# Decoder layer on one core: x3's norm and split inside the last attention batches, three expert chunks in token halves

## Chip, core and metric

One core of a Trainium2 chip runs the whole layer in one launch. The metric is the device time of that launch in microseconds; less is better.

## The reference

x is 8 sequences of 112 tokens by 256. Three blocks, each added to its input:

```
x = x + recurrent_block(layernorm(x))             # scan, then an FFN of 1024
x = x + cross_attention(layernorm(x), ctx, mask)  # 16 heads of 16, 375 keys
x = x + experts(layernorm(x))                     # 8 experts, all used, F = 1024
# experts, for each e:
g = x3 @ w_gate[e];  u = x3 @ w_up[e];  h = silu(g) * u
out += (h @ w_down[e]) * cw[:, e]
cw = softmax(x3 @ w_router) * softmax(10 * (x3 @ w_gating)), scaled to sum 1
```

## The kernel before

Each engine runs a list written out by hand and waits on counting semaphores. Tokens stand in two halves of 448 (sequences 0 to 3 and 4 to 7). Matrix products of the experts are in fp32r with both factors split in a high and a low part: three matmuls for one (`three_passes`, line 1177 for gate and up, line 1473 for down).

**Attention** runs over batches b = 0 to 7, `attend(b)` on every engine. TensorE makes the scores of two heads (`pair`, L1295) and VectorE takes their row maxima (`row_max`, L949). `turn_max` (L1302) turns the maxima, ScalarE copies them out (`max_out`), GpSimd makes `weighed` of them (`weigh_rows`, L479). TensorE makes the transposed scores (`products`, L1311) and adds mask and maxima (`biases`, L1321), ScalarE takes the exponentials (`exps`, L668). `weighted` (L1337) multiplies by the values, ScalarE copies this out (`weighted_out`, L673), `turn_o` (L1346) turns it back. VectorE divides (`output`, L960 to L965) and GpSimd adds to `xs` (`add_attention`); for the last batch VectorE does (`last_added`). weighted(b, 1), turn_o(b) and output(b) come in batch b + 1.

**x3** is the layer norm of `xs` ahead of the experts: `statistics` (bn_stats, bn_aggr and a TENSOR_SCALAR), `rsqrt` on GpSimd, `normalize` (L791). It is done in three parts, sequences 0 to 3, 4 to 6 and 7. TensorE turns it (`turn`, L1133), ScalarE copies it out (`turn_out`, L597 or L600), VectorE splits it (`split_x3`: cast L1021 and subtraction L1023).

**Experts.** The hidden size is cut in 8 chunks of 128. For chunk n TensorE does `gate_up(e, n, 0)` and `gate_up(e, n, 1)` (12 matmuls each) and the down product of chunk n - 1 (`expert_down`, 12). ScalarE applies Silu (L731), VectorE multiplies, casts and subtracts (`hidden`, L1052, L1056, L1058). Weights are loaded into `raw` in half experts by SP, cast on ScalarE three chunks ahead (`split_high`, L685), and their low part is made on GpSimd (`split_low`, L543); the ring has four slots. split_high(1, 0) comes behind silu(0, 5) and ahead of silu(0, 6) on ScalarE. gate_up(e, n, 0) waits for w_lo of its chunk and the Silu of the chunk before.

The routing weights `cw` come from `gates` (L1441) and a softmax on VectorE; eight transposes (L1523) turn them, ScalarE copies (`weights_out`, L740), SP writes them to DRAM and reads them back to all partitions (`cwb`, L399), and only behind that, in SP's queue, load expert 1.

## Time and profile before

| | us |
|---|---|
| median of 3 runs | 779.55 |
| lowest, highest | 777.76, 797.62 |
| the profiled execution | 783.77 |
| its span, first to last instruction | 782.0 |
| TensorE busy in the span | 724.5 |
| VectorE busy | 393.8 |
| GpSimd busy | 290.9 |
| ScalarE busy | 234.6 |

The trace belongs to the one profiled execution. Its times count from the first instruction. A row of a timeline gives start, duration, engine, line, operation, output and inputs, and in brackets the idle time of the engine ahead of it and what ended that. Matmuls are pipelined, so that a row's durations overlap the next row's.

### The profile page before, as it was taken

To read this page: it belongs to the slowest core of one execution; us is meant where nothing else is said; L and a number is where in the kernel's file an instruction comes from. 1 tells how busy PE (TensorE), PEld (TensorE's weight loads), DVE (VectorE), ACT (ScalarE), POOL (GpSimd) and SP (SyncE) were. 2 spreads that over 40 slices of the span, in tenths; PEclk is the share of its full clock that TensorE was granted. 3 is DMA by queue.
4 is the path that set the end of the run, shared out by engine and by line. 5 is a ranking of instruction groups with operands and counts; after the bars stand their busy time and mean duration, and the time that the engine had idled before them with its cause. 6 is when DMAs were issued, how large, how long until landed. Compare 5 with 4: busy or idle time off the path is not lost.

```text
span 782.0 us, 11249 instructions
## 1 busy us (share of the span) xinstructions
PE 724.5 (93%) x4176; PEld 635.0 (81%) x4176; DVE 393.8 (50%) x702; ACT 234.6 (30%) x428; POOL 290.9 (37%) x323
## 2 busy tenths in 40 slices
PE   4869987999999967999999999999999999999996
PEld 2549865678788746999999999999999999999995
DVE  3793436366666765434434534534534534444445
ACT  2215322244444533322222223223222223222210
POOL 2444423144455441233433433433423424424411
PEclk9999988799999977999999999999999999999999
DMA  8453014066754100720220220220220220220001
GB/s 231 119 179 102 29 65 116 30 168 191 182 151 129 46 2 0 270 83 0 81 81 0 80 80 0 80 80 0 80 80 0 80 80 1 80 81 0 0 0 47
DMA packets 41426, 60.72 MB, mean 78 GB/s; under 512 B 9549, under 2 KB 30925, under 8 KB 41010
## 3 DMA queue, kind: packets, MB, share of 16 engines
q1 hardware_dynamic: 41394, 60.30, 25.8%
q8 instruction: 19, 0.31, 0.2%
q14 instruction: 13, 0.11, 0.0%
HBM read 51.35 MB, written 8.94 MB: 77 GB/s over the span
## 4 chain that ended last, share of the span: by engine, by line
PE 82%; DVE 9%; DMA 3%; issue 2%; ACT 2%; POOL 1%; SPq 1%; DVEq 0%; ACTq 0%
PE bank L1177 44%; PE bank L1473 19%; PE bank L1295 3%; PE bank L1337 3%; DMA rowv<-rows 2%; PE bank L1311 2%; PE bank L1200 2%; PE bank L1249 2%; DVE x L791 2%; PE bank L1321 1%; PE bank L1210 1%; ACT prob L668 1%; PE bank L1219 1%; PE bank L1165 1%; DVE osum L962 1%
## 5 line engine op out<-in xcount | busy, mean ns | idle before, releaser
L1177 PE MATMUL bank<-qhl,whi 128*128 128x448 f32 x1024 | 293.8, 368 | 2.9 <-DVE qhl L1023 2.9
L543 POOL TENSOR_TENSOR wlo<-raw,whi 128x256 fp32r<-128x256 f32 x192 | 140.3, 759 | 288.3 <-ACT whi L685 288.3
L1177 PEld LDWEIGHTS bank<-qhl,whi 128*128 128x128 f32 x1024 | 193.9, 190 | 18.9 <-issue 3.6
L1052 DVE TENSOR_TENSOR hid<-bank,sg 128x896 f32<-128x896 f32 x64 | 69.8, 1091 | 256.7 <-PE bank L1177 238.7
L1177 PE MATMUL bank<-qhl,wlo 128*128 128x448 f32 x512 | 188.2, 368 | 0.0
L685 ACT ACTIVATE whi<-raw 128x256 fp32r<-128x256 f32 x192 | 66.1, 407 | 234.4 <-PE bank L1473 234.4
L1177 PEld LDWEIGHTS bank<-qhl,wlo 128*128 128x128 f32 x512 | 97.0, 190 | 7.8
L1473 PE MATMUL bank<-hhi,whi 128*128 128x448 f32 x252 | 92.2, 366 | 0.0
L1473 PE MATMUL bank<-hlo,whi 128*128 128x448 f32 x252 | 92.0, 365 | 0.0
L1473 PE MATMUL bank<-hhi,wlo 128*128 128x448 f32 x252 | 92.0, 365 | 0.0
L731 ACT ACTIVATE sg<-bank 128x896 f32<-128x896 f32 x64 | 58.9, 920 | 99.7 <-PE bank L1177 99.7
L949 DVE CUSTOM_DVE_ANT_0 scored<-bank,mbias 112x375 f32<-112x375 f32 x128 | 65.0, 545 | 34.4 <-PE bank L1295 32.1
L1058 DVE TENSOR_TENSOR hlo<-hid,hhi 128x896 fp32r<-128x896 f32 x64 | 69.9, 1093 | 2.2
L479 POOL TENSOR_TENSOR weighed<-smaxT,consts 120x448 fp32r<-120x448 f32 x32 | 29.2, 933 | 76.9 <-ACT smaxT L660 76.9
L668 ACT ACTIVATE prob<-bank 125x896 f32<-125x896 f32 x48 | 42.4, 917 | 38.0 <-PE bank L1321 38.0
L1056 DVE CAST hhi<-hid 128x896 fp32r<-128x896 f32 x64 | 49.5, 774 | 2.2
L1473 PEld LDWEIGHTS bank<-hhi,whi 128*128 128x128 f32 x252 | 47.3, 188 | 3.8
L1473 PEld LDWEIGHTS bank<-hhi,wlo 128*128 128x128 f32 x252 | 47.3, 188 | 3.7
L1473 PEld LDWEIGHTS bank<-hlo,whi 128*128 128x128 f32 x252 | 47.3, 188 | 3.7
L1295 PE MATMUL bank<-keys,qm 96*112 96x376 f32 x128 | 41.6, 393 | 8.1 <-issue 3.9
L1295 PEld LDWEIGHTS bank<-keys,qm 96*112 96x112 f32 x128 | 21.4, 184 | 20.1 <-issue 9.4
L1311 PE MATMUL bank<-qm,keys 96*125 96x224 f32 x192 | 32.2, 291 | 1.4 <-ACT prob L668 1.0
(163 smaller groups left out, 794.1 us busy)
## 6 DMA issues: line engine op xcount, KB each, us to landing
keys<-k_dram SPq DMA_DIRECT2D x48, 188.0 KB, 3.3
raw<-gate SPq DMA_DIRECT2D x16, 512.0 KB, 4.4
raw<-up SPq DMA_DIRECT2D x16, 512.0 KB, 5.4
raw<-down SPq DMA_DIRECT2D x16, 512.0 KB, 6.3
k_dram<-khl SPq DMA_DIRECT2D x16, 376.0 KB, 3.0
cwb<-cw_dram SPq DMA_DIRECT2D x1, 3584.0 KB, 12.8
qm<-q_dram SPq DMA_DIRECT2D x48, 56.0 KB, 3.0
wsq<-square SPq DMA_DIRECT2D x4, 512.0 KB, 16.0
```

The costliest lines, as they stand in the source:

```text
L543: ins = pool.tensor_tensor(chunk(wlo, n % RING, what), raw_chunk(n // 4, n % 4, what), chunk(whi, n % RING, what).bitcast(F32), ALU.subtract)
L668: act.activation(prob[:, k, t, :].rearrange("p (g t) -> p g t", g=2), bank[0:KT, 2 + 2 * (u % 2):4 + 2 * (u % 2), 0:HG * S], ACT.Exp).then ...
L685: ins = act.activation(chunk(whi, n % RING, what), raw_chunk(n // 4, n % 4, what), ACT.Copy)
L731: act.activation(sg[:, n % 2, :].rearrange("p (h t) -> p h t", h=2), pair(0), ACT.Silu)\
L949: dve.tensor_tensor_reduce(out=scored[:, i, :], in0=bank[0:S, i, 0:SK], in1=mbias[0:S, b % 2, 0:SK].bitcast(F32), scale=1.0, scalar=3 * MA ...
L1052: dve.tensor_tensor(hid[:, :].rearrange("p (h t) -> p h t", h=2), pair(2), sg[:, n % 2, :].rearrange("p (h t) -> p h t", h=2), ALU.mult).t ...
L1056: dve.tensor_copy(hhi[:, n % 2, :], hid[:, :]).then_inc(hhi_ready, 1)
L1058: dve.tensor_tensor(hlo[:, n % 2, :], hid[:, :], hhi[:, n % 2, :].bitcast(F32), ALU.subtract).then_inc(h_split, 1)
L1177: last = mm(o, w, m, start=i == 0, stop=i == n - 1)
L1295: mm(bank[0:S, i, 0:SK + 1], qm[b % 2][0:PR, h // 2, i, :], keys[b % 2][0:PR, h // 2, :], start=True, stop=True).then_inc(s_done, 1)
L1311: mm(bank[0:KT, 2 + 2 * (u % 2) + n // 2, n % 2 * 2 * S:(n % 2 + 1) * 2 * S], keys[b % 2][0:PR, p, t * KT:(t + 1) * KT], qm[b % 2][0:PR, p ...
L1473: ins = mm(bank[:, 4 + 2 * m + h, 0:HALF], w[:, ms], a[:, n % 2, half(h)], start=n == 0 and i == 0, stop=n == NF - 1 and i == 2)
```

## The change

- Layer norm of the first four sequences: `sums3` takes the statistics of one sequence in each of batches 2 to 6, `var3(0)` and the rsqrt follow in batch 5, `ln3(0)` in batch 6 between output(5) and row_max(6, 10). The two turns of x3's first half are done in batch 6, one bank each; `split_x3(0)` comes in batch 7 behind output(6).
- `output` has two operations in place of three; the second reads PSUM, `some` and `orec`.
- The expert weights' chunks 0 and 1 are split in batches 3 and 4, chunk 2 in batch 7.
- Gate and up of chunks 0, 1 and 2 are done in token halves. `early(n, j)` does the first half: four of them in batch 7's list on TensorE, two behind it. `late(n, j)` does the second half once x3's second half is there. `down_half(n, h)` does down of chunks 0 and 1 by halves. `silu0`, `silu1`, `hidden0` and `hidden1` are the matching steps on ScalarE and VectorE. `hidden1` is as `hidden0` for the second half, with g_done, u_done, h_float and h_split for its semaphores.
- The softmax of the router comes behind hidden0(1) and split_x3(1), and its second part behind hidden1(2). The turns of `cw` move from chunk 1 to chunk 4 of expert 0. split_high(0, 3) comes behind silu1(2) and the two Exps on ScalarE.
- `sg`, `hid` and `hhi` lie at other addresses.

```
-TB = ((0, 1), (6, 7), (4, 5), (2, 3), (6, 7), (6,), (6,), (0, 1), (7, 1))
+TB = ((0, 1), (6, 7), (4, 5), (2, 3), (6, 7), (6,), (6,), (7,), (7,), (3, 5))
+EB, LB = ((1, 7), (0, 2), (1, 7)), ((1, 3), (0, 2), (1, 3))
+AHEAD = len(EB)
...
-                if b == B - 1:
+                else:
+                    split_low(0, 2)
+                weigh_rows(b, 1)
+                if b in (3, 4):
+                    split_low(0, b - 3)
+                if b == BH + 1:
                     rsqrt(3, 0)
-                weigh_rows(b, 1)
...
             rsqrt(3, 1, LN3_PARTS[1])
-            for n in range(LEAD):
-                split_low(0, n)
             rsqrt(3, 2, LN3_PARTS[2])
...
                     value_out(b + 1, 1)
                 else:
-                    split_high(0, 0)
+                    act.wait_ge(k_done, KB * B)
+                    split_high(0, 2)
                 exps(b, 2)
                 if one_more:
                     value_out(b + 1, 2)
                 if two_more:
                     key_high(b + 2, 0)
+                elif one_more:
+                    turn_out(7, x3T[:, 0, half(0)])
                 max_out(b, 1)
-                if not one_more:
-                    split_high(0, 1)
-                    turn_out(7, x3T[:, :, half(0)])
                 exps(b, 3)
+                if one_more and not two_more:
+                    turn_out(8, x3T[:, 1, half(0)])
                 exps(b, 4)
-                if not one_more:
-                    split_high(0, 2)
+                if b in (3, 4):
+                    split_high(0, b - 3)
                 exps(b, 5)
...
+            def silu0(n):
+                act.wait_ge(g0_done, n + 1)
+                ge(act, h0_float, n - 1)
+                act.activation(sg[:, n % 2, half(0)], bank[:, EB[n][0], 0:HALF], ACT.Silu).then_inc(silu0_ready, 1)
+            def silu1(n):
+                act.wait_ge(g_done, n + 1)
+                if n == 2:
+                    at(act, h_float, 1)
+                act.activation(sg[:, n % 2, half(1)], bank[:, LB[n][0], 0:HALF], ACT.Silu).then_inc(silu_ready, 1)
+            silu0(0)
             weighted_out(B - 1)
-            turn_out(8, x3T[:, :, half(1)])
+            silu0(1)
+            silu0(2)
+            turn_out(9, x3T[:, :, half(1)])
+            for n in range(AHEAD):
+                silu1(n)
...
             def expert(e, more, first=False):
                 for n in range(NF):
-                    if not (first and n == 0):
+                    if not first or n >= AHEAD:
                         silu(e, n)
-                    if first and n == 1:
+                    if first and n == AHEAD + 1:
                         weights_out()
                     if n < NF - LEAD:
                         split_high(e, n + LEAD)
...
-                dve.wait_ge(o_step, 2 * b + 1)
-                dve.tensor_scalar(osum[:, :], orec[:, :], some[:, b:b + 1], None, ALU.mult).then_inc(o_step, 1)
-                dve.wait_ge(o_step, 2 * b + 2)
+                dve.wait_ge(o_step, b + 1)
                 ge(dve, o_out, b)
-                dve.tensor_tensor(att[:, :, :], o[:, :, 0:DH], osum[:, :].unsqueeze(2).to_broadcast([S, H, DH]),
-                                  ALU.mult).then_inc(o_read, 1)
+                dve.scalar_tensor_tensor(att[:, :, :], o[:, :, 0:DH], some[:, b:b + 1],
+                                         orec[:, :].unsqueeze(2).to_broadcast([S, H, DH]),
+                                         ALU.mult, ALU.mult).then_inc(o_read, 1)
...
+            def sums3(b):
+                dve.wait_ge(o_out, b + 1)
+                did(dve.bn_stats(stats[:, 3, b, :], xs[:, b, :]))
+                sync()
+                did(dve.bn_aggr(mv[:, 3, b, :], stats[:, 3, b, :]))
+            def var3(part):
+                bs = LN3_PARTS[part]
+                sync()
+                dve.tensor_scalar(var[:, 3, bs], mv[:, 3, bs, 1], LN_EPS, None, ALU.add).then_inc(var_ready, 1)
...
+                if b == BH + 2:
+                    ln3(0)
                 row_max(b, 10)
+                if b > 1:
+                    sums3(b - 2)
+                if b == BH + 1:
+                    var3(0)
...
+            def hidden0(n):
+                dve.wait_ge(silu0_ready, n + 1)
+                dve.wait_ge(u0_done, n + 1)
+                ge(dve, h0_split, n)
+                dve.tensor_tensor(hid[:, half(0)], bank[:, EB[n][1], 0:HALF], sg[:, n % 2, half(0)], ALU.mult)\
+                   .then_inc(h0_float, 1)
+                dve.wait_ge(h0_float, n + 1)
+                if n == 2:
+                    dve.wait_ge(d0_done, 1)
+                dve.tensor_copy(hhi[:, n % 2, half(0)], hid[:, half(0)]).then_inc(h0_hi, 1)
+                dve.wait_ge(h0_hi, n + 1)
+                dve.tensor_tensor(hlo[:, n % 2, half(0)], hid[:, half(0)], hhi[:, n % 2, half(0)].bitcast(F32),
+                                  ALU.subtract).then_inc(h0_split, 1)
...
             row_max(B - 1, 8)
             output(B - 2)
-            row_max(B - 1, 10)
-            row_max(B - 1, 12)
-            ln3(0)
-            row_max(B - 1, 14)
-            dve.wait_ge(o_out, B - 1)
-            statistics(3, 1, xs, LN3_PARTS[1])
-            ln3(1)
             dve.wait_ge(q_written, 64)
             split_x3(0)
+            row_max(B - 1, 10)
+            sums3(B - 3)
+            row_max(B - 1, 12)
+            row_max(B - 1, 14)
+            sums3(B - 2)
+            var3(1)
+            ln3(1)
             output(B - 1)
             last_added()
-            dve.wait_ge(o_out, B)
-            statistics(3, 2, xs, LN3_PARTS[2])
+            sums3(B - 1)
+            var3(2)
+            hidden0(0)
             ln3(2)
+            hidden0(1)
             split_x3(1)
             def hidden(e, n):
...
-            hidden(0, 0)
             dve.wait_ge(lg_done, 1)
...
                               ALU.subtract).then_inc(lg_ready, 1)
+            hidden0(2)
+            for n in range(AHEAD):
+                hidden1(n)
             dve.wait_ge(soft_exp, 2)
...
+                elif one_more:
+                    pe.wait_ge(norm_ready, 5)
+                    pe.wait_ge(v_out, NK * B)
+                    turn(7, x3, 0, ks=(0,))
...
                     pair(b + 1, 0)
+                else:
+                    early(0, 0)
                 products(b, 4)
                 weighted(b, 0, 1)
                 if one_more:
                     pair(b + 1, 2)
+                    if not two_more:
+                        pe.wait_ge(turned_out, 8)
+                        turn(8, x3, 0, ks=(1,))
                 else:
-                    pe.wait_ge(norm_ready, 5)
-                    pe.wait_ge(maxT_out, 2 * B)
-                    turn(7, x3, 0)
+                    early(0, 1)
                 biases(b, 3)
                 biases(b, 4)
                 if one_more:
                     pair(b + 1, 4)
+                else:
+                    early(1, 0)
                 products(b, 5)
                 biases(b, 5)
                 if one_more:
                     pair(b + 1, 6)
+                else:
+                    early(1, 1)
...
+            def early(n, j):
+                if j == 0:
+                    at(pe, w_lo, n + 1)
+                if (n, j) == (0, 0):
+                    pe.wait_ge(x3_split, 1)
+                    pe.wait_ge(max_ready, H * B)
+                elif (n, j) == (0, 1):
+                    pe.wait_ge(turned_out, 9)
+                elif (n, j) == (1, 0):
+                    pe.wait_ge(maxT_out, 2 * B)
+                elif (n, j) == (1, 1):
+                    pe.wait_ge(exp_done, 6 * B - 1)
+                elif (n, j) == (2, 0):
+                    pe.wait_ge(silu0_ready, 1)
+                else:
+                    pe.wait_ge(h0_float, 1)
+                products3(n, j, EB[n][j], 0).then_inc((g0_done, u0_done)[j], 1)
+            def late(n, j):
+                if (n, j) == (0, 0):
+                    pe.wait_ge(x3_split, 2)
+                    pe.wait_ge(silu0_ready, 3)
+                elif (n, j) == (1, 0):
+                    pe.wait_ge(lg_ready, 1)
+                elif (n, j) == (1, 1):
+                    pe.wait_ge(h0_float, 2)
+                elif (n, j) == (2, 0):
+                    at(pe, silu_ready, 1)
+                elif (n, j) == (2, 1):
+                    at(pe, h_float, 1)
+                products3(n, j, LB[n][j], 1).then_inc((g_done, u_done)[j], 1)
+            def down_half(n, h):
+                if h == 0:
+                    pe.wait_ge(h0_split, n + 1)
+                    if n == 0:
+                        pe.wait_ge(exp_done, 6 * B)
+                        pe.wait_ge(o_read, B)
+                else:
+                    at(pe, h_split, n + 1)
+                    if n == 0:
+                        pe.wait_ge(h0_float, 3)
+                wh, wl = chunk(whi, n % RING, 2), chunk(wlo, n % RING, 2)
+                for m in range(KB):
+                    ms = slice(m * P, (m + 1) * P)
+                    for i, (w, a) in enumerate(((wh, hhi), (wh, hlo), (wl, hhi))):
+                        ins = mm(bank[:, 4 + 2 * m + h, 0:HALF], w[:, ms], a[:, n % 2, half(h)],
+                                 start=n == 0 and i == 0, stop=False)
+                ins.then_inc((d0_done, chunk_used)[h], 1)
...
             weighted(B - 1, 1, 0)
             weighted(B - 1, 1, 1)
-            gate_up(0, 0, 0, (0,))
+            early(2, 0)
             turn_o(B - 1)
-            gate_up(0, 0, 1, (0,))
+            pe.wait_ge(norm_ready, 6)
+            turn(9, x3, 1, range(BH - 1))
+            early(2, 1)
             pe.wait_ge(in_router, 16)
+            pe.wait_ge(silu0_ready, 2)
             gates(0)
+            down_half(0, 0)
+            down_half(1, 0)
             pe.wait_ge(norm_ready, 7)
-            turn(8, x3, 1, range(BH - 1, BH))
-            pe.wait_ge(turned_out, 9)
-            pe.wait_ge(x3_split, 2)
-            gate_up(0, 0, 0, (1,))
-            gate_up(0, 0, 1, (1,))
+            turn(9, x3, 1, range(BH - 1, BH))
+            pe.wait_ge(turned_out, 10)
             gates(1)
-            for n in range(1, NF):
+            late(0, 0)
+            late(0, 1)
+            late(1, 0)
+            late(1, 1)
+            down_half(0, 1)
+            late(2, 0)
+            late(2, 1)
+            down_half(1, 1)
+            for n in range(AHEAD, NF):
+                if n == AHEAD + 2:
+                    pe.wait_ge(cwT_ready, 1)
                 gate_up(0, n, 0)
                 gate_up(0, n, 1)
-                if n == 1:
+                if n == AHEAD + 1:
                     pe.wait_ge(cw_ready, 1)
+                    at(pe, silu_ready, n + 1)
                     for b in range(B):
-                        ins = pe.transpose(bank[0:E, 6 + b // BH, (b % BH) * S:(b % BH + 1) * S],
+                        ins = pe.transpose(bank[0:E, b // BH, (b % BH) * S:(b % BH + 1) * S],
                                            cw[:, b, :], ident[0:S, 0:S])
                     ins.then_inc(cwT_done, 1)
-                expert_down(0, n - 1, n == 1)
+                expert_down(0, n - 1)
```

## Rows read from the trace of the kernel before

**Rows 1.** The page: shares of the chain that ended last, by engine.
```profile
PE 82%; DVE 9%; DMA 3%; issue 2%; ACT 2%; POOL 1%; SPq 1%; DVEq 0%; ACTq 0%
```

**Rows 2.** Timeline of TensorE's matmuls, from batch 7 to chunk 4 of expert 0.
```profile
265.80 0.59 PE L1311 MATMUL bank<-qm,keys 96*125 96x224 f32 x4
...
275.93 0.31 PE L1302 MATMUL bank<-consts,smax 112*120 112x112 f32 x1 [1.02 <-DVE smax L949]
...
286.07 1.38 PE L1133 MATMUL bank<-consts,x 112*128 112x112 f32 x6 [4.84 <-DVEq L1017]
287.98 2.44 PE L1337 MATMUL bank<-prob,vs 125*17 125x112 f32 x48 [0.53 <-DVE qhl L1023]
...
298.58 0.64 PE L1133 MATMUL bank<-consts,x 112*128 112x112 f32 x2 [1.94 <-DVEq L1017]
302.16 1.09 PE L1177 MATMUL bank<-qhl,whi 128*128 128x448 f32 x2 [2.95 <-DVE qhl L1023]
...
313.61 0.93 PE L1523 MATMUL bank<-consts,cw 112*8 112x112 f32 x8
...
324.16 0.56 PE L1177 MATMUL bank<-qhl,whi 128*128 128x448 f32 x2
...
331.45 0.57 PE L1177 MATMUL bank<-qhl,whi 128*128 128x448 f32 x2
```

**Rows 3.** Windows of 1 us: busy time by engine, then clock, DMA share, GB/s.
```profile
283.00:284.00 1.00, 0.00 (x0) 0.00 (x0) 1.00 (x1) 0.00 (x0) 1.00 (x2) 0.84 0.00 0
...
293.00:294.00 1.00, 1.00 (x6) 0.97 (x5) 0.15 (x1) 0.00 (x0) 0.00 (x0) 0.54 0.00 0
...
297.00:298.00 1.00, 0.00 (x0) 0.00 (x0) 1.00 (x1) 0.00 (x0) 1.00 (x1) 0.67 0.00 0
...
307.00:308.00 1.00, 1.00 (x10) 1.00 (x9) 0.92 (x1) 0.00 (x0) 0.00 (x0) 0.71 0.00 0
```

**Rows 4.** Waits of TensorE, 122 to 268 us: total, times, longest.
```profile
PE bank L1295 <- DVE smax L949: 1.4, 5, 0.3
```

**Rows 5.** Timeline of VectorE: output(2), then x3 after batch 7.
```profile
200.19 1.44 DVE L962 TENSOR_SCALAR osum<-orec,some 112x16 f32<-112x16 f32 x1
...
279.30 6.65 DVE L791 TENSOR_SCALAR x<-xs,mv,rstd 112x256 f32<-112x256 f32 x3 [1.72 <-POOL rstd L431]
...
293.85 0.26 DVE L960 RECIPROCAL orec<-bank 112x16 f32<-112x16 f32 x1 [5.92 <-PE bank L1346]
...
296.82 1.65 DVE L791 TENSOR_SCALAR x<-xs,mv,rstd 112x256 f32<-112x256 f32 x1 [0.66 <-POOL rstd L431]
...
300.92 1.09 DVE L1023 TENSOR_TENSOR qhl<-x3T,qhl 128x896 fp32r<-128x896 f32 x1
```

**Rows 6.** Line 791 after 270 us: ns shortest, median, longest, first and last start.
```profile
L791 DVE TENSOR_SCALAR x<-xs,mv,rstd x8: 401/408/5599, 273.2 to 296.8; 112x256 f32<-112x256 f32 x8
```

**Rows 7.** Timeline of GpSimd, batch 7's end.
```profile
276.62 1.83 POOL L479 TENSOR_TENSOR weighed<-smaxT,consts 120x448 fp32r<-120x448 f32 x2 [4.02 <-ACT smaxT L660]
...
279.24 6.25 POOL L543 TENSOR_TENSOR wlo<-raw,whi 128x256 fp32r<-128x256 f32 x9
...
296.73 1.59 POOL L563 MEMSET acc<- 128x1792 f32 x1
```

**Rows 8.** Timeline of ScalarE, chunk 1 of expert 0.
```profile
310.82 1.01 ACT L685 ACTIVATE whi<-raw 128x256 fp32r<-128x256 f32 x3
311.86 1.28 ACT L731 ACT_TABLE_LOAD   x1
313.15 0.92 ACT L731 ACTIVATE sg<-bank 128x896 f32<-128x896 f32 x1
314.58 0.91 ACT L740 ACTIVATE cwT<-bank 8x896 f32<-8x896 f32 x1 [0.51 <-PE bank L1523]
```

**Rows 9.** SP's issue of expert 1's last load, and the time it took to land.
```profile
319.29 0.43 SPq L319 DMA_DIRECT2D raw<-down  x1
...
raw<-down SPq DMA_DIRECT2D x1, 512.0 KB, 14.7
```

99 lines of the change are left out of this document (53 added, 46 removed).

## The prediction

> **What bounds the kernel now.** I first read the chain that ended last: 82% of the span is TensorE, 9% VectorE [rows 1]. Once the expert loop runs, nothing is to be had: a chunk is 36 matmuls, and from the start of chunk 3 to that of chunk 4 it takes 331.45 - 324.16 = 7.29 us without a gap, 0.2025 us a matmul [rows 2]. So I measure everything up to the point X at which TensorE begins the gate of chunk 3; behind X the work is the same in both kernels, save where something new stands in its way. Then the timeline of TensorE between batch 7 (first products at 265.80) and X (324.16), 58.36 us [rows 2]. What lies there at full pace is batch 7's own matmuls (about 12.4 us without gaps), two more turns of x3 (1.5), the last weighted sums and their turn (1.9), the two router halves (1.7), three gate/up pairs and two downs, 96 x 0.2025 = 19.4, and eight turns of cw (0.9): 37.8. So some 20.6 us are waits and a slow clock. The waits: 4.84 us before the turn of x3's second half, 1.94 before its last sequence, 2.95 before the second half of chunk 0 [rows 2], and about 3 in small ones. The clock table by microsecond shows it at 2.4 GHz until 283.8 (2.6 us after TensorE had gone idle), at 1.2 until 293.9, at 2.4, at 1.2 again from 297.7, one microsecond into the second wait, and back at 307.6, 5.4 us after dense matmuls began at 302.16 [rows 3]. That accounts for the rest.
>
> Why the longest wait: one VectorE row, three TENSOR_SCALAR of x3, takes 6.65 us where three of 0.4 are due [rows 5]; one of them lasted 5.60 us [rows 6]. Beside it GpSimd ran nine subtractions of w_lo without a pause, 279.24 to 285.49 [rows 7]. VectorE was held until GpSimd's run ended.
>
> **The change, part by part.** Batches 1 to 5. output() loses its small TENSOR_SCALAR, which took 1.44 us while GpSimd ran [rows 5], for one fused operation that reads PSUM. Behind it TensorE waited five times, 1.4 us in all, for the row maxima [rows 4]: -1.4, bounds -2 and 0. sums3 adds about 0.5 us of VectorE a batch (an estimate: four sequences' statistics took 2.2 in before) where 1.0 to 1.4 was freed: hidden. split_high(0,0) and (0,1), 1.0 us each on ScalarE [rows 8], come between two exponentials in batches 3 and 4; the delayed one is next needed after the batch boundary: 0, up to +0.5 each. Their split_low on GpSimd fall where it is idle.
>
> Batch 6. ln3(0), four TENSOR_SCALAR of 0.40 that overlap to 1.4 us [rows 6], goes ahead of row_max(10), and GpSimd's add_attention (0.73) may hold it: 1.4 to 2.1. sums3(4) adds 0.5, the fusion gives back 0.3. VectorE already ended last before the second turn_max of such a batch (the same place in batch 7 has a wait of 1.02 [rows 2]); so TensorE waits 1.6 to 2.3 more, its eight turns of x3 partly inside that: +1.9.
>
> Batch 7. The statistics (2.2 us) and ln3(0) (1.4) leave VectorE, and split_x3(0) comes in, 1.75 (the cast and the 1.09 subtraction, [rows 5]), plus sums3 twice. I place the last row maximum at 9.9 us after the batch's start where it was 10.1: 0, up to +0.7 if add_attention holds the cast. Sum to here: +0.5 to +0.8.
>
> From the last turn_max to X, t counted from the batch's first products, at full clock. early(0,0), (0,1), (1,0), (1,1) are 6 matmuls or 1.2 us each and fill the gaps in which batch 7 waited for maxima, weigh_rows (1.83, [rows 7]) and exponentials: TensorE is through batch 7 at 18.0 and through weighted at 19.4. Before, that end of batch came at 15.4 (286.07 less the wait of 4.84) and weighted's at 24.6 (287.98 + 2.44); so 5.2 us are won already [rows 2]. silu0(0) loads its table (1.28, [rows 8]) behind the last exponential: 19.5. early(2,0) to 20.8; turn_o to 21.3; first six turns to 22.0. Now VectorE's chain ends last: output, last_added, sums3, var3, from 293.85 to 296.16 in before, 2.3 us with the operation that goes [rows 5], to 23.4; hidden0(0)'s product at 24.0 lets early(2,1) go (TensorE waits 2.0). Its cast meets GpSimd's memset of acc, 1.59 us [rows 7], which held a TENSOR_SCALAR to 1.65 before [rows 5]: I put h0_split 1 at 26.6, without that 25.0. ln3(2), hidden0(1) to 28.7. TensorE: early(2,1), gates(0), down_half(0,0), down_half(1,0) to 30.0, last turns 30.2; ScalarE's two copies about 1.0 (0.91 for one of the same columns in all [rows 8]): 31.3; gates(1), and split_x3(1) 1.75: 33.1. Then late and down_half in one stream, 8 x 1.21 = 9.7: 42.8.
>
> At X stands a new wait: w_lo 4. split_high(0,3) is queued on ScalarE behind silu1(2), a load of the Exp table and the two Exps. From late(2,0)'s end at 40.4: silu 0.6 (0.92 for twice the columns), table 1.3, split_high 1.0 [rows 8], two Exps of 64 columns and the hand-overs 0.6 (an estimate), GpSimd 2.1 (three of the nine above [rows 7]): 46.0 = X, 3.2 us of it idle. Before, X was at 58.4; at full clock that is -12.4. The clock will not hold: gaps of 2.0, 0.8, 0.9, 1.1 and 1.1 us lie between 22 and 33, and before it fell one microsecond into a gap of 1.94. If it is low from about 25 until 5.4 us after dense work starts at 33, the part between costs 2.8 and the part behind 2.7: X at 51.5, -6.9. I take -8.5, ends -12.4 and -4.
>
> The Trainium skill (ScalarE: Activation LUTs, What ACT_TABLE_LOAD costs) adds a drain of about 1.38 us to each change of table; that would put X 1.4 us later. The row decides here: the load of 1.28 at 311.86 is followed at 313.15 by the Silu [rows 8].
>
> Behind X. The eight turns of cw, formerly ahead of it, are now in chunk 4: +0.8. They are the head of a chain that nobody has waited for so far: ScalarE's copy (0.91, ends 315.49, [rows 8]), SP's write and 3.6 MB broadcast, and behind them in SP's queue the loads of expert 1; the last one is issued at 319.29 and lands 14.7 later, 334.0 [rows 9], 18.5 us after the copy. split_high(1,0) in chunk 5 waits for that load, and silu(0,6) stands behind it on ScalarE; the gate of chunk 7 waits for silu(0,6). From the end of the turns to that gate TensorE has a down and two chunks, 2.43 + 2 x 7.29 = 17.0 us. The chain needs 1.1 (copy) + 18.5 + 1.0 (split_high) + 0.9 (silu) + 0.2 = 21.7. TensorE waits 4.7 us. Before, the turns stood three chunks earlier, 21.9 us more of room. And 4.7 us idle is what cost the clock before: it stayed low for 5.4 and 7.8 us after work resumed, +2.7 to +3.9 [rows 3]; I take 3.0, ends 0 and 3.9.
>
> Sum: +0.7 - 8.5 + 0.8 + 4.7 + 3.0 = +0.7, at the likely low clock; with X's clock lost only half as long, -2. I take -2. The profiled execution took 783.77 with a span of 782.0; the median of the runs is 779.55, 4.2 lower, and I carry the difference over: 777.5.
>
> **Rivals.** *The late load is no wait.* It lands sooner since it no longer shares the moment with other traffic, or the order on ScalarE leaves enough room. For: 4.7 us is the difference of two sums of 17 and 22. Against: every term has a row. Then +0.7 - 8.5 (to -12.4) + 0.8 = -7 to -11: 768.5 to 772.5.
> *The clock takes it all (slower).* It falls at batch 7's end, and, having come back, again in the 3.2 us at X and in the 4.7 us at chunk 7; the point from which this decides is that waits of 1 to 3 us are enough, as the second fall of before had only one microsecond of idle time ahead of it. For: it fell twice in 14 us before [rows 3]. Against: the wait of 1.02 before the second turn_max of batch 7 did not do it [rows 2, 3]. Price: +0.7 - 6.9 + 2.7 (fall at X) + 0.8 + 4.7 + 3.9 = +5.9: 785.5.
> *It does what it says, fully.* No fall, and no wait at chunk 7: -12.4 + 1.5, and batches gain 2 instead of losing: -14: 765.5.
> *GpSimd's lock bites.* Three split_low in a row (6.4 us) behind X can hold hidden1(2)'s cast or the cws TENSOR_SCALAR as the nine held x3. The cast would end near 48.4; down of chunk 2 needs it at 50.8, so 1.8 us of room are left: costs 0 now, up to +3 if ScalarE runs late. The Trainium skill (SBUF — State Buffer, SBUF: two separate sides) has VectorE and GpSimd share a port pair under an exclusive lock, held for the whole instruction; the 5.60 us row is a hold over a run of them, and by the page's reading the hold would be 0.7 us at most. It is in the range, not a case.
>
> **How the numbers follow.** Forecast (771 to 782.5, waits as worked out) 0.62; late load no wait 0.20; clock takes it all 0.12; everything works 0.06. The range that leaves out at most 2 in 10 goes from 768 to 785. Within 2% (15.6 us, about what a measurement of this kernel can tell from no change) lie nearly all: faster 0.04, same 0.94, slower 0.02.
>
> **What would show it.** The three TENSOR_SCALAR near batch 7's end take 1.1 us; no TensorE wait over 2.5 us between turn_max(7,1) and the late products; X some 8 us earlier than 324; a wait of about 3 us there that ends on GpSimd; a wait of 4 to 5 us before the gate of chunk 7, ended by ScalarE's Silu behind split_high(1,0); a clock of 1.2 GHz near 290 to 305 and again after chunk 7's wait. Wrong, if the last two are missing (faster), or if batch 6 grew by over 3 us (slower).

## The result, and the profile after

The changed kernel is **slower**: 793.64 us (median of 4, 791.42 to 798.92) against 779.95 (4 runs of the kernel before on the same chip, 777.76 to 797.62), ratio 1.0154 [1.0101, 1.0208]. Timed again in more rounds: 793.46 (12 runs) against 783.62 (23 runs), ratio 1.0118 [1.0085, 1.0152], some 9 us. Both intervals lie above 1, so it is slower by 1 to 2%. The medians are of all executions, the ratios of the fast ones alone. The forecast was 777.5, at most 785.

The profiled execution took 795.35 with a span of 793.2, 11.2 more than before. I cut both spans into the same four stretches. The first ends at the first pair of heads: 113.60 before, 117.32 after. X is the start of the gate of chunk 3, as in the prediction.

```
stretch                                     before   after   difference  predicted
start to first pair of heads                113.60   117.32     +3.7        0
first pair to batch 7's first products      152.20   151.98     -0.2       +0.7
batch 7 to X (the gate of chunk 3)           58.36    54.69     -3.7       -8.5
X to the end                                457.84   469.20    +11.4       +8.5
```

**The start** varies from one execution to the next, in the changed kernel itself too. Here the load of `rows` landed at 25.69 where it was 22.99 before, and the first eight matmuls behind it took 5.22 us instead of 3.27. In the second profile of the changed kernel these are 22.16 and 3.27, the first pair comes at 111.54, and the span is 788.2. Over the 14 profiles of this study the first pair came between 111.54 and 118.17.

That second profile also checks the table. Its stretches behind the first pair differ from before by +0.5, -3.4 and +11.1, in all +8.3 where the first has +7.5.

**From batch 7 to X.** The timeline of TensorE's matmuls (start, us, engine, line, operation and tiles, idle time before it and what ended that), against [rows 2]:

```profile
269.30 0.66 PE L1385 MATMUL bank<-qm,keys 96*125 96x224 f32 x4
...
276.63 0.90 PE L1369 MATMUL bank<-keys,qm 96*112 96x376 f32 x2 [1.07 <-DVE smax L974]
...
278.15 0.98 PE L1369 MATMUL bank<-keys,qm 96*112 96x376 f32 x2 [0.22 <-DVE smax L974]
...
289.73 1.34 PE L1411 MATMUL bank<-prob,vs 125*17 125x112 f32 x48
...
296.16 1.11 PE L1251 MATMUL bank<-qhl,whi 128*128 128x448 f32 x2 [2.17 <-DVE hid L1073]
...
307.52 1.75 PE L1511 MATMUL bank<-wrt,x3T 128*112 128x16 f32 x16 [1.07 <-ACT x3T L605]
...
323.99 1.11 PE L1251 MATMUL bank<-qhl,whi 128*128 128x448 f32 x2 [3.14 <-POOL wlo L550]
...
334.14 0.56 PE L1251 MATMUL bank<-qhl,whi 128*128 128x448 f32 x2
```

The waits of 4.84, 1.94 and 2.95 us of [rows 2] are gone; in their place stand 2.17, 1.07 and, at X, 3.14. What ate the gain is in the windows, against [rows 3] (length, busy time of TensorE, its weight loads, VectorE, ScalarE and GpSimd, then TensorE's clock, DMA share, GB/s):

```profile
278.00:279.00 1.00, 0.81 (x3) 0.56 (x4) 0.95 (x5) 0.89 (x1) 0.73 (x2) 0.91 0.00 0
279.00:280.00 1.00, 1.00 (x9) 0.81 (x11) 1.00 (x5) 0.00 (x0) 0.00 (x0) 0.50 0.00 0
...
282.00:283.00 1.00, 1.00 (x6) 0.90 (x6) 0.00 (x0) 0.00 (x0) 1.00 (x2) 0.88 0.00 0
...
296.00:297.00 1.00, 0.84 (x2) 0.80 (x3) 0.96 (x2) 0.54 (x1) 1.00 (x2) 0.50 0.00 0
...
322.00:324.00 2.00, 0.01 (x1) 0.01 (x1) 1.86 (x5) 1.98 (x6) 2.00 (x4) 0.80 0.00 0
324.00:326.00 2.00, 2.00 (x5) 1.81 (x6) 0.67 (x2) 0.79 (x1) 2.00 (x4) 0.50 0.05 12
...
330.00:332.00 2.00, 2.00 (x11) 1.85 (x11) 0.04 (x1) 0.00 (x0) 0.00 (x0) 0.99 0.00 0
...
360.00:362.00 2.00, 0.22 (x1) 0.25 (x2) 0.33 (x1) 2.00 (x6) 1.09 (x2) 0.69 1.04 357
362.00:364.00 2.00, 2.00 (x6) 1.78 (x7) 1.93 (x3) 0.56 (x2) 2.00 (x3) 0.50 0.19 62
```

A value of 0.50 is 1.2 GHz. The clock fell inside batch 7, behind the two short waits for row maxima; these maxima stand on VectorE behind the new split_x3(0) (273.96 to 276.11), whose subtraction took 1.50 us, not 1.09, while GpSimd's add_attention ran. It fell again from about 296 to 306, behind the wait of 2.17; and once more from about 310 to 313. At X it fell during the wait of 3.14 and came back 6 us after work resumed: chunk 3, whose work before took 7.29 us, takes 334.14 - 323.99 = 10.15.

VectorE shows the first aim met, against [rows 5, 6]: x3's three TENSOR_SCALAR take 1.06 us, not 6.65. The hold by the memset came as expected, 1.84 us for the cast where the next one took 0.40. It cost nothing: the low part made behind it was ready at 298.64, and TensorE came to down_half(0, 0) only at 301.43.

```profile
284.65 1.06 DVE L816 TENSOR_SCALAR x<-xs,mv,rstd 112x256 f32<-112x256 f32 x3 [4.17 <-POOL rstd L434]
...
296.14 1.84 DVE L1078 CAST hhi<-hid 128x448 fp32r<-128x448 f32 x1
...
299.87 0.40 DVE L1078 CAST hhi<-hid 128x448 fp32r<-128x448 f32 x1
```

**Behind X.** ScalarE's and GpSimd's timelines show what X waits for: a table load, two Exps and the split stand behind the last silu, and w_lo 4 follows them.

```profile
318.46 0.55 ACT L743 ACTIVATE sg<-bank 128x448 f32<-128x448 f32 x1 [3.11 <-PE bank L1251]
319.03 1.28 ACT L762 ACT_TABLE_LOAD   x1
320.32 0.41 ACT L762 ACTIVATE lg<-lg 112x64 f32<-112x64 f32 x2
320.63 2.85 ACT L690 ACTIVATE whi<-raw 128x256 fp32r<-128x256 f32 x9
...
339.97 0.91 ACT L765 ACTIVATE cwT<-bank 8x896 f32<-8x896 f32 x1 [2.28 <-PE bank L1670]
...
359.81 1.03 ACT L690 ACTIVATE whi<-raw 128x256 fp32r<-128x256 f32 x3 [14.05 <-DMA raw<-down]
360.74 0.90 ACT L757 ACTIVATE sg<-bank 128x896 f32<-128x896 f32 x1
```

```profile
321.79 6.27 POOL L550 TENSOR_TENSOR wlo<-raw,whi 128x256 fp32r<-128x256 f32 x9 [24.06 <-ACT whi L690]
```

The same ScalarE rows show the second wait. The split at 359.81 stood idle for 14.05 us, waiting for the down load, and the silu queued behind it releases the gate of chunk 7. SP's queue, against [rows 9], has the broadcast of cw ahead of that load; and TensorE waits:

```profile
342.61 0.34 SPq L402 DMA_DIRECT2D cwb<-cw_dram  x1
343.49 0.41 SPq L320 DMA_DIRECT2D raw<-gate  x1
...
344.70 0.43 SPq L322 DMA_DIRECT2D raw<-down  x1
```

```profile
361.78 1.09 PE L1251 MATMUL bank<-qhl,whi 128*128 128x448 f32 x2 [4.82 <-ACT sg L757]
```

So +11.4 behind X is: 2.9 for the clock at X, 0.8 for the turns of cw, 4.8 for the wait, 2.9 for the clock behind it. The last is what the stretch from the turns of cw to the end, 454.2 us, has beyond the wait and the 446.5 that it takes in the first kernel below, where nothing waits.

### The profile page after: what moved, and what is told of

Same layout as the page of the kernel before. It is cut to its first block, busy times and chain, and to the rows that moved or that the text cites. A ratio compares the mean times of both kernels' runs of the same rounds, so it can differ in the third digit from the quotient of the medians.

```text
span 793.2 us, 11257 instructions
## 1 busy us (share of the span) xinstructions
PE 733.6 (92%) x4176; PEld 642.6 (81%) x4176; DVE 385.1 (49%) x703; ACT 234.7 (30%) x432; POOL 292.1 (37%) x323
## 4 chain that ended last, share of the span: by engine, by line
PE 80%; DVE 6%; DMA 6%; ACT 3%; issue 2%; SPq 1%; POOL 1%; DVEq 0%; ACTq 0%; POOLq 0%
PE bank L1251 42%; PE bank L1598 17%; PE bank L1369 3%; DMA rowv<-rows 3%; PE bank L1411 2%; PE bank L1385 2%; PE bank L1323 2%; PE bank L1274 2%; DMA raw<-down 2%; PE bank L1395 2%; PE bank L1284 1%; PE bank L1293 1%; ACT prob L673 1%; PE bank L1239 1%; PE bank L1572 1%
## 5 line engine op out<-in xcount | busy, mean ns | idle before, releaser
L1251 PE MATMUL bank<-qhl,whi 128*128 128x448 f32 x1024 | 297.9, 373 | 10.6 <-ACT sg L757 4.8
L1251 PEld LDWEIGHTS bank<-qhl,whi 128*128 128x128 f32 x1024 | 196.6, 193 | 27.9 <-issue 6.0
L1124 DVE TENSOR_TENSOR hid<-bank,sg 128x896 f32<-128x896 f32 x61 | 66.6, 1091 | 256.8 <-PE bank L1251 228.0
L1251 PE MATMUL bank<-qhl,wlo 128*128 128x448 f32 x512 | 190.2, 371 | 0.0
L1598 PE MATMUL bank<-hhi,whi 128*128 128x448 f32 x244 | 89.2, 366 | 0.0
L1598 PE MATMUL bank<-hlo,whi 128*128 128x448 f32 x244 | 89.1, 365 | 0.0
L1598 PE MATMUL bank<-hhi,wlo 128*128 128x448 f32 x244 | 89.1, 365 | 0.0
L757 ACT ACTIVATE sg<-bank 128x896 f32<-128x896 f32 x61 | 56.2, 921 | 99.2 <-PE bank L1251 99.2
L1130 DVE TENSOR_TENSOR hlo<-hid,hhi 128x896 fp32r<-128x896 f32 x61 | 67.1, 1099 | 2.1
L1128 DVE CAST hhi<-hid 128x896 fp32r<-128x896 f32 x61 | 47.8, 783 | 2.1
```

What stands on the lines that cost most here:

```text
L757: act.activation(sg[:, n % 2, :].rearrange("p (h t) -> p h t", h=2), pair(0), ACT.Silu)\
L1124: dve.tensor_tensor(hid[:, :].rearrange("p (h t) -> p h t", h=2), pair(2), sg[:, n % 2, :].rearrange("p (h t) -> p h t", h=2), ALU.mult).t ...
L1128: dve.tensor_copy(hhi[:, n % 2, :], hid[:, :]).then_inc(hhi_ready, 1)
L1130: dve.tensor_tensor(hlo[:, n % 2, :], hid[:, :], hhi[:, n % 2, :].bitcast(F32), ALU.subtract).then_inc(h_split, 1)
L1251: last = mm(o, w, m, start=i == 0, stop=i == n - 1)
L1598: ins = mm(bank[:, 4 + 2 * m + h, 0:HALF], w[:, ms], a[:, n % 2, half(h)], start=n == 0 and i == 0, stop=n == NF - 1 and i == 2)
```

## The experiments

The first four kernels take the two waits behind batch 7 apart: the late load and X.

**Load first.** In SP's program of the changed kernel, expert 1's first half goes ahead of cw's broadcast.

```diff
+            at_all(sp, (w_hi, 4), (w_lo, 4))
+            load_experts(1, 0)
             sp.wait_ge(cwT_ready, 1)
...
-            with sp.Fori(1, E) as e:
+            at_all(sp, (w_hi, 8), (w_lo, 8))
+            load_experts(1, 1)
+            with sp.Fori(2, E) as e:
```

> The changed kernel, with SP's loads of expert 1's first half issued as soon as w_lo 4 is there and ahead of the wait for cwT; the second half stays behind the broadcast. Theory A (the late load is a wait and costs the clock too): the wait of 4.8 us before chunk 7's gate goes, and the 2.9 us of slow clock behind it: 7.7 us less than the changed kernel, about 786 us. Theory B (the wait only moves, for instance to the second half of expert 1, loaded behind the broadcast): under 3 us less. Theory C (the loss of the changed kernel lies ahead of chunk 3, in its start or in attention): no more than 5 us of its 13 come back.

Measured: 785.44 (10 runs), 1.0005 [0.9971, 1.0040] to before. No wait at chunk 7 is left; from the turns of cw to the end 446.5 us instead of 454.2, -7.7. That is the whole of what was claimed: 4.8 of wait and 2.9 of clock. Shown.

**Split 3 early.** The split of chunk 3 goes ahead of what it stood behind, on ScalarE and on GpSimd.

```diff
+            split_low(0, 3)
...
-            for n in range(LEAD, NF):
+            for n in range(LEAD + 1, NF):
...
+            split_high(0, 3)
```

> The changed kernel, with split_high(0, 3) behind silu0(1) on ScalarE and split_low(0, 3) ahead of rsqrt(3, 2) on GpSimd. Theory A: the wait of 3.1 us for w_lo at chunk 3 goes, and with it the 2.9 us of slow clock behind it: 6.0 us less than the changed kernel, about 787.5. The wait before chunk 7 stays at 4.8. Theory B (the clock is low there anyway, or the wait passes to h_split or to the table load): 0 to 3 us less.

Measured: 788.33 (10 runs), 1.0061 [1.0017, 1.0106]. The wait at X is gone, chunk 7's stays (4.49). First pair to turns of cw: 214.42 against 221.68, -7.3. Of this, -5.5 lies between batch 7's first products and the turns, where 6.0 was expected; the other -1.8 lies in attention, which is the same in both kernels. Shown, and independent of the late load.

**Both.** The two edits together.

```diff
+            load_experts(1, 0)
             sp.wait_ge(cwT_ready, 1)
...
+            split_low(0, 3)
...
+            split_high(0, 3)
```

> Both edits together. Theory A: the sum, 13.7 us less than the changed kernel, about 780, level with the kernel before; behind chunk 3 the trace then takes 458.6 us to the end, as before (457.8) and 0.8 for the turns of cw. Theory B: the two waits share a cause and the sum is well under 13.

Measured: 778.23 (4 runs), 0.9895 [0.9842, 0.9947]. The change with its two side effects mended is faster than the kernel before, by about 1% (by the medians of all runs, 778.23 against 782.98, by 0.6%). Against the changed kernel the trace has -6.0 between batch 7 and the turns and -7.7 behind them, the 13.7 of the expectation; attention took 1.3 more in this execution. The wait of 2.41 ahead of early(2,1) remains, and so does the clock at 1.2 GHz behind it (297 to 306.6, and again for 3 us from about 310).

**Late cw alone.** The kernel before, with only the turns of cw moved to chunk 4, their copy and waits with them.

```diff
-                    if first and n == 1:
+                    if first and n == 4:
...
+                if n == 5:
+                    pe.wait_ge(cwT_ready, 1)
```

> The kernel before, with one part of the change alone: the turns of cw stand in chunk 4 of expert 0 (banks 0 and 1) and not in chunk 1. Theory A: a wait of some 4.8 us before chunk 7's gate appears, ended by ScalarE's Silu behind split_high(1, 0), and 2.9 us of slow clock behind it: 7.7 us more than before, about 787.5. Theory C (the late load costs nothing by itself, what the changed kernel loses is elsewhere): within 2 us of before.

Measured: 791.21 (10 runs), 1.0091 [1.0047, 1.0136]. In its timeline of TensorE:

```profile
358.30 1.09 PE L1177 MATMUL bank<-qhl,whi 128*128 128x448 f32 x2 [4.75 <-ACT sg L731]
```

From the turns to the end 453.21; without a wait it would be 468.39 of before less three chunks (21.9), 446.5. So one moved step of 0.9 us, with nothing else of the change, costs 6.7. The late load is the move's own effect, shown from both sides.

This trace shows one thing more. GpSimd's nine subtractions run beside x3's three TENSOR_SCALAR as in [rows 6, 7], and none of the three is held beyond one of them; TensorE then waits 0.48 us where it waited 4.84 [rows 2], and comes from batch 7's first products to the second half of chunk 0 in 32.42 us instead of 36.36. No edit of this kernel lies ahead of that point. So the 5.60 us hold, and the longest wait that the change was to remove, are not in every execution. VectorE (as in [rows 6]: ns shortest, median, longest, first and last start) and TensorE:

```profile
L791 DVE TENSOR_SCALAR x<-xs,mv,rstd x3: 804/814/821, 283.3 to 284.8; 112x256 f32<-112x256 f32 x3
```

```profile
285.72 0.80 PE L1133 MATMUL bank<-consts,x 112*128 112x112 f32 x6 [0.48 <-DVEq L1017]
```

**Warm at X.** Fourteen matmuls that nobody reads, ahead of the wait at X in the changed kernel: is chunk 3's slowness the clock?

```diff
+            at(pe, silu_ready, 2)
+            at(pe, h_float, 2)
+            for i in range(14):
+                mm(bank[:, 0, 0:HALF], chunk(whi, 2, 0)[:, 0, :], x3hi[:, 0, half(0)], start=True, stop=True)
```

> The changed kernel with 14 matmuls of no use (448 columns, into bank 0, overwritten after) on TensorE ahead of its wait for w_lo 4 at chunk 3; 14 x 0.2 = 2.8 us of the 3.1 us wait are filled. The wait itself stays. Theory A (idle time at chunk 3 makes the clock fall, and the slow clock costs 2.9 us by itself): the clock stays at 2.4 GHz, chunk 3 starts where it did and takes 7.3 us in place of 10.15, 2.9 us less in all, about 790 where the changed kernel has 793. Theory B (the slow matmuls behind the wait have another cause than idleness, or the added work is late itself): no change, or up to 2.8 us more.

```profile
322.94 3.01 PE L1663 MATMUL bank<-qhl,whi 128*128 128x448 f32 x14
326.28 0.67 PE L1251 MATMUL bank<-qhl,whi 128*128 128x448 f32 x2 [0.34 <-POOL wlo L550]
...
333.69 0.57 PE L1251 MATMUL bank<-qhl,whi 128*128 128x448 f32 x2
```

Chunk 3 takes 333.69 - 326.28 = 7.41 instead of 10.15. The data came no sooner (X is 54.83 us behind batch 7's first products, 54.69 without the fillers); only TensorE was busy meanwhile. So +2.7 at X is the clock. The time, 795.21 (4 runs), 1.0137 [1.0002, 1.0272], is too wide to tell 2.7 us.

**Warm tail.** The same with 10, 3, 5 and 5 such matmuls in the gaps behind batch 7's last exponential.

```diff
+            pe.wait_ge(exp_done, 6 * B)
+            for i in range(10):
+                mm(bank[:, 4, 0:HALF], chunk(whi, 2, 0)[:, 0, :], x3hi[:, 0, half(0)], start=True, stop=True)
```

> The changed kernel with matmuls of no use in the gaps behind batch 7: 10 ahead of early(2, 1), 3 ahead of down_half(0, 0), 5 ahead of the wait for turned_out 10 and 5 behind gates(1). Theory A (what ate the expected 8.5 to 12.4 us ahead of chunk 3 is the clock of 1.2 GHz from 296 to 313): the clock stays high, chunk 3 is reached 47 to 49 us behind the start of batch 7 in place of 54.7; 6 to 8 us less than the changed kernel. The waits named in the prediction (GpSimd's memset before the cast, ScalarE's copies, the split) then end last again. Theory B (VectorE's chain and the copies end last, the slow matmuls lie beside them): 0 to 2 us less. Theory C: the fillers delay the stream, 1 to 3 us more.

Measured: 789.5 (10 runs), 1.0040 [0.9988, 1.0092]. The clock stays at 1.00 from 287 to 320. From batch 7's wait for its maxima to X: 42.81 instead of 47.36, -4.6, less than the 6 to 8 expected: early(2,1) starts 19.53 us behind that wait in both kernels, so VectorE's chain sets it at either clock, and the last five fillers stand in the way themselves for 1.1 us. From expert 1 on a chunk took 7.44 us in this execution where it takes 7.29 in the others, so of its later stretches nothing is read.

**Splits moved in the kernel before.** Is it GpSimd's run of nine that held x3 [rows 6, 7]? The weights' splits are spread over batches 3, 4 and 7, all else stays.

```diff
+                if b in (3, 4):
+                    split_low(0, b - 3)
...
-            for n in range(LEAD):
-                split_low(0, n)
```

> The kernel before with one part of the change alone: weight chunks 0 and 1 are split in batches 3 and 4, chunk 2 in batch 7, so that GpSimd's nine subtractions no longer run beside the TENSOR_SCALAR of x3. Theory A (the hold by GpSimd made the 4.84 us wait and the clock's first fall): the three TENSOR_SCALAR take 1.1 us and not 6.65; the wait goes down to under 1 us and 3 to 8 us are saved, about 775 to 779 where before has 782 to 783. Theory B (another operation ends last there at once, the copy of x3T or the split): 0 to 2 us.

Measured: 781.7 (10 runs), 0.9940 [0.9885, 0.9995]. VectorE and TensorE:

```profile
270.03 2.57 DVE L792 TENSOR_SCALAR x<-xs,mv,rstd 112x256 f32<-112x256 f32 x4
...
277.43 1.06 DVE L792 TENSOR_SCALAR x<-xs,mv,rstd 112x256 f32<-112x256 f32 x3 [1.72 <-POOL rstd L431]
```

```profile
273.93 0.45 PE L1303 MATMUL bank<-consts,smax 112*120 112x112 f32 x1 [2.21 <-DVE smax L950]
```

The three take 1.06 and the wait of 4.84 is gone. But the three splits that now run at 269.93 hold the four TENSOR_SCALAR of ln3(0) to 2.57 (they had overlapped to 1.4), each for one subtraction at most (ns shortest, median, longest below), and TensorE waits 2.21 for the maximum behind them.

```profile
L792 DVE TENSOR_SCALAR x<-xs,mv,rstd x4: 402/793/820, 270.0 to 272.2; 112x256 f32<-112x256 f32 x4
```

First pair to cw: 192.56 instead of 200.01, 7.4 less than in a trace of before that has the hold of 5.60; the times give 0.6%, some 5 us. That GpSimd's run made the wait in that trace is shown; it is not in every execution, as the fourth kernel has it.

**Both, and warm.** The third kernel with the fillers of the sixth.

```diff
+            pe.wait_ge(h0_float, 2)
+            for i in range(5):
+                mm(bank[:, 2, 0:HALF], chunk(whi, 2, 0)[:, 0, :], x3hi[:, 0, half(0)], start=True, stop=True)
```

> The changed kernel with the three repairs in one: expert 1's first half loaded ahead of the broadcast, split_high(0, 3) early, and the fillers behind batch 7. Theory A: the sum of the repairs, 13.7 plus 6 to 8 less than the changed kernel, about 771 to 774; 9 to 12 us faster than before. Theory B (the fillers give nothing): as the two repairs alone, 1.0% faster than before, about 775 to 778.

Measured: 773.84 (4 runs), 0.9851 [0.9735, 0.9967]. First pair to turns of cw 212.36 against 217.05: -4.7 for the fillers in the tail, again.

**The changed kernel again**, not edited, in more rounds.

> The changed kernel as it is, once more and with more rounds beside before. Theory A (the stages read in the two traces hold the whole loss, 11.4 us behind chunk 3 less 3.9 ahead of it, and the 3.7 us by which the profiled execution's first pair came later is a chance of the initial loads): 7 to 9 us slower than before, a ratio of 1.009 to 1.012. Theory B (the start is later because of the change too): 11 to 13 us, 1.014 to 1.017, and the first pair of heads again some 4 us later than in before.

Measured: the ratio of 1.0118 given above. Both waits are there again:

```profile
319.21 1.11 PE L1251 MATMUL bank<-qhl,whi 128*128 128x448 f32 x2 [3.08 <-POOL wlo L550]
...
356.70 1.09 PE L1251 MATMUL bank<-qhl,whi 128*128 128x448 f32 x2 [4.48 <-ACT sg L757]
```

**Reordered.** The two repairs, and real work in the gaps in place of fillers: gates(0) ahead of early(2,1), x3's last turn between the two down_halves, the memset behind expert 0's splits.

```diff
-            early(2, 1)
             pe.wait_ge(in_router, 16)
             pe.wait_ge(silu0_ready, 2)
             gates(0)
+            early(2, 1)
             down_half(0, 0)
-            down_half(1, 0)
             pe.wait_ge(norm_ready, 7)
             turn(9, x3, 1, range(BH - 1, BH))
+            down_half(1, 0)
             pe.wait_ge(turned_out, 10)
```

> The two repairs (expert 1's first half loaded first, split_high(0, 3) early), and TensorE's list behind batch 7 in another order: gates(0) ahead of early(2, 1), the last turn of x3 between the two down halves; GpSimd's memset of acc behind its splits of expert 0. No fillers. Theory A: the gap of 2.4 us before early(2, 1) loses the 0.8 to 1.6 us of gates(0), the gap of 1.1 before gates(1) goes: 1.5 to 2.5 us less than the two repairs alone, 1.2% faster than before; if the clock then does not fall, 3 us more. Theory B (the clock falls at the same place and the slow stream takes what is won): level with the two repairs alone, 1.0% faster than before.

Measured: 769.9 (6 runs) against 783.62 (23), 0.9834 [0.9793, 0.9874], the best kernel here. TensorE, and one window of 32 us for this kernel and then for the changed one, which reaches batch 7 4.0 us later:

```profile
292.43 0.67 PE L1258 MATMUL bank<-qhl,whi 128*128 128x448 f32 x2 [0.92 <-DVE hid L1080]
```

```profile
286.00:318.00 32.00, 30.15 (x210) 27.39 (x199) 20.35 (x40) 13.10 (x27) 7.73 (x11) 1.00 0.16 50
```

```profile
286.00:318.00 32.00, 28.27 (x172) 25.16 (x171) 14.05 (x26) 7.96 (x12) 2.10 (x2) 0.79 0.00 1
```

Behind batch 7 no gap over 0.92 is left, and the clock holds at 1.00 there; the fall inside batch 7 remains. First pair to cw 208.77: 12.9 less than the changed kernel, 8.3 less than the one with both repairs, 8.0 of it behind batch 7's first products. The expectation had at most 5.5, so it undercounted what the order gives.

**Fusion alone.** The kernel before with only output()'s fused operation.

```diff
-                dve.tensor_scalar(osum[:, :], orec[:, :], some[:, b:b + 1], None, ALU.mult).then_inc(o_step, 1)
...
+                dve.scalar_tensor_tensor(att[:, :, :], o[:, :, 0:DH], some[:, b:b + 1],
+                                         orec[:, :].unsqueeze(2).to_broadcast([S, H, DH]),
+                                         ALU.mult, ALU.mult).then_inc(o_read, 1)
```

> The kernel before with the fused output() alone. Theory A: the five waits for row maxima of 0.29 us go, batches 2 to 5 take 17.9 us each in place of 18.2; 1.4 us less in all, which the times cannot tell and the trace can. Theory B (another wait ends last in the same place): the batches stay at 18.2.

Measured: 780.65 (10 runs), 0.9966 [0.9929, 1.0003], not to be told from none by time. By the trace a batch is 219.28 - 201.90 = 17.38 where it was 18.22, 0.84 less in each of batches 2 to 5. Batch 1 grew from 19.54 to 22.03: TensorE now comes too early for the load of batch 2's queries. So attention gains some 1 us in all. First pair to cw is 197.16 against 200.01; the other 1.7 lie behind batch 7, where the clock was low for less time beside nearly the same waits, and aren't shown to be the edit's.

```profile
201.90 0.48 DVE L963 SCALAR_TENSOR_TENSOR att<-bank,some,orec 112x256 f32<-112x256 f32 x1
...
219.28 0.48 DVE L963 SCALAR_TENSOR_TENSOR att<-bank,some,orec 112x256 f32<-112x256 f32 x1
```

```profile
171.22 0.97 PE L1294 MATMUL bank<-keys,qm 96*112 96x376 f32 x2 [2.38 <-DMA qm<-q_dram]
```

Why 0.84, when TensorE's wait for the maxima was 0.29 a batch? The same three rows of TensorE, in before and then here:

```profile
219.76 0.78 PE L1311 MATMUL bank<-qm,keys 96*125 96x224 f32 x4
220.83 0.89 PE L1295 MATMUL bank<-keys,qm 96*112 96x376 f32 x2 [0.29 <-DVE smax L949]
221.56 0.57 PE L1321 MATMUL bank<-weighed,mbias 120*125 120x448 f32 x2
```

```profile
220.62 0.78 PE L1310 MATMUL bank<-qm,keys 96*125 96x224 f32 x4
221.24 0.50 PE L1294 MATMUL bank<-keys,qm 96*112 96x376 f32 x2
221.58 0.57 PE L1320 MATMUL bank<-weighed,mbias 120*125 120x448 f32 x2
```

From the first start to the third it is 1.80 against 0.96. The pair of heads started 0.45 later than it could, of which the row counts 0.29 as idle, and took 0.39 longer from its start to the next row's, since its second matmul waits for a maximum too; that part stands as busy time in the row.

**Reordered and warm.** The tenth with 7, 4 and 4 fillers.

```diff
+            pe.wait_ge(exp_done, 6 * B)
+            for i in range(7):
+                mm(bank[:, 4, 0:HALF], chunk(whi, 2, 0)[:, 0, :], x3hi[:, 0, half(0)], start=True, stop=True)
```

> As the reordered version, with fillers in what is left of the gaps: 7 ahead of early(2, 1), 4 ahead of down_half(0, 0), 4 behind gates(1). Theory A: the clock stays at 2.4 GHz behind batch 7, 5 to 7 us less than the two repairs alone, 1.6 to 1.9% faster than before. Theory B (fillers beyond the order give nothing): as the reordered version.

Measured: 771.03 (6 runs), 0.9871 [0.9828, 0.9915]; first pair to cw 208.47 against 208.77. Fillers give nothing once real work keeps TensorE busy.

## Why the prediction was wrong

The forecast of 777.5 failed, and with it the range. What happened is the mechanism of the rival to which it gave 0.12, the clock takes it all, but not that rival's time either: 785.5 is 8 below the measured one. That rival's sum is +5.9. Measured over the same stretches: -0.2 - 3.7 + 2.9 + 0.8 + 4.8 + 2.9 = +7.5. The rest of the 11.2 is the start of attention, 3.7, which the second profile does not have (111.54 against before's 113.60). From the forecast's -2 to +7.5 are 9.5 us: 4.8 at the step from batch 7 to X, 2.9 for the clock behind X's wait, which was left out, 2.7 that the forecast took off without a row, and -0.9 in the batches.

- **Batches 1 to 5, -1.4.** Direction right, size off: batches 2 to 5 take 0.84 less each, -3.4, not 0.29, because the idle time in [rows 4] is only part of what the maxima cost (eleventh kernel). Against it batch 1 takes 2.6 more, which the forecast did not have: the wait for qm grew from 1.52 to 2.80, and the clock fell behind it. *Batch 6, +1.9*: 18.84 where it was 16.82, +2.0. Ahead of batch 1 it was -1.5, where both kernels do the same work; in the second profile -0.5. Together -0.2 (second profile +0.5) against +0.7.
- **Batch 7 to X, -8.5.** This step failed first. The working had -6.9 with the clock low from 25 to 38, and I took -8.5, part of the way back to the full clock's -12.4, with no row for that. The waits were well placed (2.2 for 2.0 ahead of early(2,1), 1.1 for 1.1 at gates(1), 3.1 for 3.2 at X). But TensorE was through batch 7 20.4 us after its start, not 18.0: the sum had it at full clock, and the clock fell in the middle of it, behind waits of 1.07 and 0.22. The forecast's ground against that, that the wait of 1.02 before had not done it [rows 2, 3], did not carry over; here a second wait follows, and whether that decides isn't shown. X came at 54.7, not at 51.5, let alone 49.9. The fillers of the sixth and eighth kernels give back 4.6 and 4.7.
- **The wait at X, 3.2.** Right: 3.14, ended by GpSimd behind the Exps and their table load. *Its clock, 2.7.* This is the term that the forecast left out: it counted the clock behind chunk 7's wait and not behind X's, though both were argued from the same rows. It measured 2.9, and 2.7 by the fillers of the fifth kernel.
- **The late load, 4.7 and 3.0.** Right, 4.8 and 2.9; by the fourth kernel 6.7 in all, and by the first 7.7. The landing took 15.1 us where 14.7 was taken over from [rows 9].
- **-2 in place of +0.7.** The sum of the steps was +0.7, and the forecast was taken 2.7 below it, half of the 5.5 us for the clock ahead of X; but -8.5 had given back 1.6 of these already. With the term at X (+2.9) and X itself at -3.7, it would have been some +8 (0.7 + 2.9 + 4.8).
- **779.55 less 4.2.** The offset of the profiled execution to the median was carried over as if it belonged to the kernel. The start of attention, 113.60 in that one and 111.5 to 118.2 elsewhere, moves by more than that from one execution to the next, and the hold of 5.60 us [rows 6], which that execution had and the fourth kernel's had not, is worth 3.9 by itself.
- **Why the longest wait.** The prediction read from one trace that VectorE is held until GpSimd's run ends, and counted the wait of 4.84 as the kernel's. The eleventh kernel's trace has the hold again (one TENSOR_SCALAR of 5.60), the fourth's has not. So part of what the change was to win was not there to be won in every execution of the kernel before.
- **The fully working rival, -14.** Its terms, -12.4 + 1.5 - 2, give -12.9. Nothing else rests on it.
- **GpSimd's lock.** The rival did not bite behind X: no VectorE operation that TensorE waited for fell into the nine from 321.79. The memset held the cast to 1.84, beyond its own 0.40 by nearly the memset's 1.59. Beside GpSimd's subtractions of 0.73 each, a TENSOR_SCALAR took 0.82 at most in the fourth and seventh kernels, so none was held for more than one of them. In before and the eleventh kernel one took 5.60, a hold over a run; what decides between the two is not shown. The Trainium skill (SBUF — State Buffer, SBUF: two separate sides) has a shared-port operation hold the lock for its whole instruction. The memset and the fourth and seventh kernels agree with that, the two rows of 5.60 don't, and there the measurement decides.
- **The table change.** The Trainium skill (ScalarE: Activation LUTs, What ACT_TABLE_LOAD costs) adds a drain of about 1.38 us. Disagrees: the load of 1.28 at 319.03 is followed at 320.32 by the Exp. Nor would it explain the miss, as X's wait is the one forecast.

What remains open: the medians are 13.7 and 9.8 us apart in the two measurements (by the ratios some 12 and 9), and the traces behind the first pair account for 7.5 and 8.3. Two things can widen the gap, and no run here says by how much. Before's profiled execution had the hold of 5.60; against one without it the loss would be 3.9 larger, some 12 (an estimate from the fourth kernel's trace). And the first pair came above 116 us in 6 of the 10 profiles of the changed kernel and its variants and in 1 of the 4 of the kernel before and its variants; whether that is chance isn't shown, though the changed kernel itself had 117.32 and 111.54.

## What to carry to other kernels

When a step is moved later, follow its DMAs to the queue's end: here 0.9 us of turns, three chunks later, delayed the loads behind a 3.6 MB broadcast and cost 6.7 us, and issuing the prefetch first cost nothing. Price every wait of a bound TensorE together with the half-clocked work behind it, each of them, and take no term back towards the hopeful end without a row: behind the first pair of heads waits of 2.17 to 4.82 us lowered the clock each time, and waits of 1.75 to 2.05 some of the time; then fill such gaps with work that is ready, as the reordered kernel did for 1.7% where the change as made lost 1.2%. Count the gain of a moved step against the latest of everything it now meets, since two small repairs turned this change's sign. And look for a long wait in more than one execution before counting on its end: 4.84 us in one trace was 0.48 in another.

## What the runs showed that I had not expected

The wait of 2.80 us in batch 1, for batch 2's queries, is priced like those in the tail: the windows of the changed kernel have the clock at 0.50 from 174 to 178, and 0.54 after.

```profile
174.00:176.00 2.00, 2.00 (x18) 1.76 (x22) 1.02 (x4) 0.00 (x0) 0.00 (x0) 0.50 0.16 24
176.00:178.00 2.00, 2.00 (x24) 1.56 (x16) 0.56 (x3) 0.00 (x0) 0.00 (x0) 0.50 1.01 250
178.00:180.00 2.00, 2.00 (x9) 1.68 (x8) 0.91 (x3) 1.50 (x2) 0.00 (x0) 0.54 0.97 269
```

In the kernel before, the wait at this place was 1.52, in the fourth kernel 1.86, and the clock stayed at 1.00 in both. Batch 1 took 22.15 us instead of 19.54: it lost 1.3 to the load and, as the fused output had put it 0.8 ahead, some 2.2 to the clock. And a down load of 512 KB took 15.1 us to land behind the broadcast and its own two neighbours, where the median of the 16 down loads is 6.5.
